# Respacing the steps of a graph kernel's build, with more of its work on GpSimd and in larger instructions

**Profiler page.** One profiled execution on the slowest core, in us unless ns is written; L12 is line 12 of the kernel. 1 busy time (PEld: TensorE's weight loads), 2 busy tenths in 40 slices (PEclk: granted clock), 3 DMA queues, 4 the chain that ended last, 5 costly groups with the idle time before them and its releaser, 6 DMA issues.

```text
span 415.9 us, 9070 instructions
## 1 busy us (share of the span) xinstructions
PE 316.8 (76%) x3457; PEld 281.7 (68%) x3457; DVE 304.3 (73%) x676; ACT 218.2 (52%) x640; POOL 143.5 (34%) x234
## 2 busy tenths in 40 slices
PE   1485829538668776888787989999984779999992
PEld 0243417337557665787786979999973769999981
DVE  5775696488869999999999541877777870876533
ACT  4138487985344644556565336555453315656342
POOL 1321553539996755666665200000010000000000
PEclk9999955656998999999999999999997969999998
DMA  4550000013320000200000000000000000000001
GB/s 117 132 159 1 2 0 0 3 26 81 104 78 0 2 2 2 4 3 3 2 2 2 2 2 1 2 2 2 2 1 2 0 2 2 12 14 15 8 13 28
DMA packets 21332, 8.63 MB, mean 21 GB/s; under 512 B 15030, under 2 KB 20762, under 8 KB 21284
## 3 DMA queue, kind: packets, MB, share of 16 engines
q1 hardware_dynamic: 17482, 5.06, 5.2%
q0 software_dynamic: 672, 2.14, 1.8%
q10 hardware_dynamic: 3130, 0.80, 0.9%
HBM read 5.92 MB, written 3.26 MB: 22 GB/s over the span
## 4 chain that ended last, share of the span: by engine, by line
DVE 41%; PE 40%; ACT 7%; issue 6%; POOL 3%; DMA 1%; SPq 0%; POOLq 0%; DVEq 0%; ACTq 0%
PE ps L1106 19%; DVE build_words L390 9%; DVE build_words L392 7%; DVE out_deg L601 5%; PE ps L1206 4%; PE ps L1207 3%; PE ps L1047 3%; POOL build_words L705 2%; ACT state L848 2%; PE ps L1082 2%; PE ps L1027 2%; PE ps L1032 2%; DVE counts L426 2%; PE ps L1191 1%; DVE first_words L437 1%
## 5 line engine op out<-in xcount | busy, mean ns | idle before, releaser
L705 POOL TENSOR_SCALAR build_words<-build_words 128x125 bf16<-128x125 bf16 x174 | 115.8, 698 | 94.5 <-PE ps L1047 73.1
L826 ACT ACTIVATE counts<-ps 128x900 bf16<-128x900 f32 x87 | 80.0, 920 | 78.3 <-PE ps L1047 78.3
L1106 PE MATMUL ps<-part_words,counts 125*128 125x192 bf16 x1250 | 115.8, 250 | 5.9 <-DVE part_words L551 4.2
L1047 PE MATMUL ps<-build_words 128*128 128x75 bf16 x1044 | 71.6, 237 | 61.9 <-DVE build_words L392 52.8
L1106 PEld LDWEIGHTS ps<-part_words,counts 125*128 125x128 bf16 x1250 | 107.6, 100 | 9.9 <-DVE part_words L551 4.4
L1047 PEld LDWEIGHTS ps<-build_words 128*128 128x128 bf16 x1044 | 59.8, 118 | 73.8 <-DVE build_words L392 58.7
L390 DVE TENSOR_TENSOR build_words<-ps,build_words 128x1250 bf16<-128x1250 bf16 x87 | 69.8, 802 | 7.2 <-PE ps L1047 6.8
L1082 PE MATMUL ps<-part_words,counts 125*128 125x192 bf16 x625 | 61.9, 251 | 0.0
L750 POOL COPY build_words<-state 125x272 f32<-125x272 f32 (+2 forms) x14 | 5.5, 393 | 153.3 <-PE ps L1193 153.3
L1082 PEld LDWEIGHTS ps<-part_words,counts 125*128 125x128 bf16 x625 | 54.7, 103 | 0.6
L601 DVE TENSOR_REDUCE out_deg<-counts 125x1 f32<-125x783 bf16 x60 | 53.4, 960 | 0.2
(11 more groups left out here) (146 smaller groups left out, 381.7 us busy)
## 6 DMA issues: line engine op xcount, KB each, us to landing
xs<-in_x ACTq DMA_DIRECT2D x1, 781.2 KB
kept_rows<-state SPq DMA_DIRECT2D x1, 781.2 KB
out<-xs SPq DMA_DIRECT2D x5, 125.0 KB
edge_pairs<-in_dst SPq DMA_DIRECT2D x1, 402.5 KB
edge_pairs<-in_edge_weight SPq DMA_DIRECT2D x1, 402.5 KB
edge_pairs<-in_dst SPq DMA_DIRECT2D x1, 402.0 KB
edge_pairs<-in_edge_weight SPq DMA_DIRECT2D x1, 402.0 KB
counts<-counts SPq DMA_DIRECT2D x2, 196.0 KB, 3.0
```

Source lines behind the costliest of these rows:

```text
L705: gp.tensor_scalar(hot_s[:, n % 2, w // J, 0:P, w % J], iota_s[:, 0:P, 0], key_s[:, GW * n + w:GW * n + w + 1], None, ALU.is_equal).then_i ...
L826: act(counts[:, :, GD * g:GD * (g + 1)].rearrange("p b (k n) -> p b k n", k=2), ps_win[g % 2][:, :, 0:HALF * KEYS].rearrange("p k (b n) -> ...
L1047: last = mm(o, hot_s[:, q, w // J, :, w % J], hot_k[:, q, w // J, :, w % J].rearrange("p (b d) -> p b d", b=NB), start=True, stop=True, sk ...
L1106: last = mm(ps_sum[K % 2][:, n, 0:PARTS], counts[0:P, s, k * P:k * P + 128], parts[(T + 1) % 2][0:P, s, :], start=(s == 0 and n % 2 == 0), ...
```

**Old kernel.**

| what | value |
| --- | --- |
| median of 3 runs | 422.98 us (417.92 to 424.03) |
| the profiled execution | 417.7 us, span 415.9 us |
| TensorE matmuls / weight loads | 316.8 us (76%) / 281.7 us (68%) |
| VectorE | 304.3 us (73%) |
| ScalarE | 218.2 us (52%) |
| GpSimd | 143.5 us (34%) |
| DMA | 8.63 MB, 22 GB/s to HBM over the span |

**Computes.**

```python
edge_index = jnp.stack([src, dst])
h = jnp.maximum(_layernorm(x, axis=-1), 0.0)
x = x + _L0_gnn_ref(h, edge_index, L0_gnn_W, L0_gnn_b)
h = jnp.maximum(_layernorm(x, axis=-1), 0.0)
x = x + _L1_gnn_ref(h, edge_weight1, src, dst, ...)
# L0: deg by src; dis = rsqrt(deg); w = -(dis[row] * dis[col])
#     relu(h @ W[0] + segment_sum(w * h[row], col) @ W[1] + b)
# L1: two rounds of
#     feat = concat([hv[dst], hv[src], he]); act = feat @ W_msg[t].T + b_msg[t]
#     a = segment_sum(act, dst); hv = gru_cell(a, hv, ...)
```

**Modification.** The steps become 8, 39 and 40 groups. GpSimd marks the rows of step 1 ahead of its first one-hots, and their sum stands ahead of group 0 on TensorE; step 2 is marked behind group 0. The lane sums of a step are cut in four, one behind each of four groups. The first normalisation, 75 ScalarE instructions of one block each before, becomes four VectorE instructions over all blocks and one ScalarE square. In round 0 the blocks are finished by four and not by two; the scaling of the sums and the two splits of the new state go from VectorE to GpSimd. The products of round 0 start at group 20, not 24. The diff, cut to its core:

```diff
-STEP_GROUPS = [6, 40, 41]
-FIRST = [0, 6, 46]
+STEP_GROUPS = [8, 39, 40]
+FIRST = [0, 8, 47]
...
+FOURS = [range(k, min(k + 4, NB)) for k in range(0, NB, 4)]
...
-SUMS_FROM = 24
+SUMS_FROM = 20
...
-UNIT_AT = [max(SUMS_FROM + u * 62 // 47, last_group_of(u // 2) + 2) for u in range(2 * (NB - 1))]
+UNIT_AT = [max(SUMS_FROM + u * (NGRP - 1 - SUMS_FROM) // 47, last_group_of(u // 2) + 2) for u in range(2 * (NB - 1))]
...
-FINISH_AT = [t + 5 if t < NGRP - 12 else t + 4 for t in TURN_AT[:-1]] + [TURN_AT[-1] + 2]
+FINISH_AT = [TURN_AT[2 * q + 1] + 3 + GAP[q] for q in range(NQ - 1)] + [TURN_AT[-1] + 2]
...
-        MARK, PICK, KEYS_AT, ROWS, LANES = [None, 0, 2], [None, 1, 4], [None, 5, 8], [None, 0, 3], [None, (1, 2), (5, 6)]
-        WT = [12, 13, 14, 15]
-        IDX = 5
...
-        LN_SUM, LN_MEAN, LN_SQUARE, LN_VAR, LN_ROOT, LN_END, LN_OUT = 1, 7, 7, 13, 13, 15, 15
-        ENDS, DEGREE = 9, 12
-        SPLIT = [18, 20]
+        ROWS_2, PICK, KEYS_AT, LANES = 0, [None, 1, 2], [None, 6, 10], [None, 1, 5]
+        WT = [13, 14, 15, 16]
+        IDX = 2
+        LN_MEAN, LN_CENTRE, LN_VAR, LN_ROOT, LN_OUT = 3, 4, 7, 7, 9
+        ENDS, DEGREE, DEGREE_ROOT, SCALES = 10, 13, 13, 15
+        SPLIT = 15
...
# VectorE
+            def read_first(n):
...
+                red(x1f[q][:, 0:m, F:], ps_first[q][0:P, 0:m, 0:PARTS].rearrange("p b (k f) -> p b f k", k=3),
+                    AX.X, ALU.add).then_inc(first_read, 1)
+
+            def finish_four(q, part):
+
+                gb, m = four(q), len(FOURS[q])
...
-                elif part == 3:
-                    v.wait_ge(hi_out, n + 1)
-                    tt(a, state[:, gb, 0:F], hi, ALU.subtract).then_inc(first_rest, 1)
-                else:
-                    v.wait_ge(mid_out, n + 1)
-                    tt(lo, a, mid, ALU.subtract).then_inc(first_parts, 1)
...
+                if g == ROWS_2:
+                    mark_rows(2)
...
+                    v.wait_ge(x_in, 16)
+                    link(red(lns[:, 0, :], xs[:, :, :], AX.X, ALU.add))
+                elif g == LN_CENTRE:
+                    stt(scaled, bc(lns[:, 0, :]), -1.0 / F, xs[:, :, :], ALU.mult, ALU.add).then_inc(ln_centred, 1)
                 elif g == LN_VAR:
...
+                    v.wait_ge(squared, 1)
+                    link(red(lns[:, 1, :], squares, AX.X, ALU.add))
+                    link(ts(lns[:, 2, :], lns[:, 1, :], 1.0 / F, EPS, ALU.mult, ALU.add))
...
+                elif g == LN_OUT:
...
+                    link(stt(state[:, :, 0:F], scaled, 0.0, bc(lns[:, 0, :]), ALU.max, ALU.mult))
# GpSimd
+            def mark_rows(j):
...
+                g.wait_ge(dve, at["last_of"])
+                for k in range(RT):
+                    i = gp.tensor_scalar(rows_buf[j][:, k, :], iota_w[:, w0:w0 + n], last_of[:, k:k + 1], None, ALU.is_gt)
+                i.then_inc(rows_marked[j], 1)
...
+            def scale_first(n):
...
+                gp.tensor_tensor(xh, xh, ndis[:, gb].unsqueeze(2).broadcast_to([P, m, F]), ALU.mult).then_inc(first_x1, 1)
+
+            def split_four(q, part):
...
+                if part == 3:
+                    g.wait_ge(hi_out, q + 1)
+                    gp.tensor_tensor(a, state[:, gb, 0:F], hi, ALU.subtract).then_inc(first_rest, 1)
+                else:
+                    g.wait_ge(mid_out, q + 1)
+                    gp.tensor_tensor(lo, a, mid, ALU.subtract).then_inc(first_parts, 1)
...
+            mark_rows(1)
             g.wait_ge(hot_tables, 3)
...
# ScalarE
+                if g == LN_CENTRE:
+                    a.wait_ge(ln_centred, 1)
+                    act(squares, scaled, ACT.Square).then_inc(squared, 1)
...
# TensorE
-            sum_lanes(0, 0)
-            sum_lanes(0, 1)
+            for part in range(2):
+                for half in range(2):
+                    sum_lanes(0, half, part)
+            sum_rows(1)
...
+                if g == ROWS_2:
+                    sum_rows(2)
                 for j in range(1, STEPS):
...
+                    if LANES[j] <= g < LANES[j] + 4:
+                        sum_lanes(j, (g - LANES[j]) // 2, (g - LANES[j]) % 2)
```

More of the change, by code:

```diff
@@ L39 @@
 ACC = F + 2
-G0 = 2
-PAIRS = [range(k, min(k + G0, NB)) for k in range(0, NB, G0)]
-NT = len(PAIRS)
+PAIRS = [range(k, min(k + 2, NB)) for k in range(0, NB, 2)]
+FOURS = [range(k, min(k + 4, NB)) for k in range(0, NB, 4)]
+NT, NQ = len(PAIRS), len(FOURS)
 CHUNKS = [slice(0, 13), slice(13, NB)]
-SUMS_FROM = 24
+SUMS_FROM = 20
+FIRST_WORDS = 2 * 2 * 2 * F + 2 * P + 2 * 4 * F + 2 * 4 * F + 20
 def last_group_of(k):
     return min(NGRP - 1, (P * k + 127) // GD)
-UNIT_AT = [max(SUMS_FROM + u * 62 // 47, last_group_of(u // 2) + 2) for u in range(2 * (NB - 1))]
+UNIT_AT = [max(SUMS_FROM + u * (NGRP - 1 - SUMS_FROM) // 47, last_group_of(u // 2) + 2) for u in range(2 * (NB - 1))]
 X1_AT = [UNIT_AT[2 * t[-1] + 1] + 3 for t in PAIRS[:-1]] + [NGRP + 3]
 TURN_AT = [a + 1 for a in X1_AT[:-1]] + [X1_AT[-2] + 5]
-GAP = [2 if t < NGRP - 12 else 1 for t in TURN_AT]
-FINISH_AT = [t + 5 if t < NGRP - 12 else t + 4 for t in TURN_AT[:-1]] + [TURN_AT[-1] + 2]
+GAP = [2 if TURN_AT[min(2 * q + 1, NT - 1)] < NGRP - 12 else 1 for q in range(NQ)]
+FINISH_AT = [TURN_AT[2 * q + 1] + 3 + GAP[q] for q in range(NQ - 1)] + [TURN_AT[-1] + 2]
 STEPS_END = FINISH_AT[-1] + 4 * GAP[-1] + 1
@@ L118, in build_program @@
         tab_d, tab_s, tab_d2, tab_s2 = (late(b, 1104, RT * ROW, FP16) for b in range(3, 7))
-        rows_buf = [late(slice(7, 14), lo, GW * n, FP16) for lo, n in zip((1104, 1180, 1664), STEP_GROUPS)]
+        rows_buf = [late(slice(7, 14), lo, GW * n, FP16) for lo, n in zip((1104, 1204, 1676), STEP_GROUPS)]
         pick_2 = late(slice(7, 14), 2160, GW * STEP_GROUPS[0], FP16)
@@ L122, in build_program @@
         lane_1 = late(5, 2004, 984, F32)
-        negw = late(6, 2004, NWIN, FP16)
         iota_w = late(14, 1104, NWIN, FP16)
         row_of = late(15, 1104, NWIN, FP16)
-        square = late(11, 2240, 2 * F, F32, parts=P)
-        he_junk = [late(7 + d, 2240, 2 * ROW, BF16) for d in range(D)]
+        he_junk = [late(7 + d, 2260, 2 * ROW, BF16) for d in range(D)]
         he_rows = [late(14 + k, 2108, 8 * ROW, F32) for k in range(NHB)]
@@ L140, in build_program @@
         g_rows = g_(NB * F, parts=P).rearrange("p (b f) -> p b f", f=F)
+        negw = part_words[:, 0, 0:NWIN // 2].bitcast(FP16)
+        squares = part_words[0:P, 0, NWIN // 2:NWIN // 2 + NB * F].rearrange("p (b f) -> p b f", f=F)
         parts = [part_words[:, k, :].bitcast(BF16).rearrange("p (b f) -> p b f", f=PARTS) for k in range(2)]
@@ L148, in build_program @@
         wihT = p_(2 * 3 * F).rearrange("p (t k) -> p t k", t=2)
-        f_ = Carve(first_words[:, :], 2 * G0 * 2 * F + 2 * P + 2 * G0 * F + 3 * G0 * F + 4 * G0)
-        x1f = [f_(G0 * 2 * F, parts=P).rearrange("p (b f) -> p b f", f=2 * F) for _ in range(2)]
+        f_ = Carve(first_words[:, :], FIRST_WORDS)
+        x1f = [f_(2 * 2 * F, parts=P).rearrange("p (b f) -> p b f", f=2 * F) for _ in range(2)]
         xTf = [f_(P) for _ in range(2)]
[L153 to L156, removed]
+        prod = [f_(4 * F, parts=P).rearrange("p (b f) -> p b f", f=F) for _ in range(2)]
+        u0 = f_(4 * F, parts=P).rearrange("p (b f) -> p b f", f=F)
+        sq0 = f_(4 * F, parts=P).rearrange("p (b f) -> p b f", f=F)
+        u0 = [u0] * (NQ - 1) + [sq0[:, 3:4]]
+        stat0 = f_(4 * 5, parts=P).rearrange("p (k b) -> p k b", k=4)
+        stat_of = lambda q: stat0[:, :, 0:4] if q < NQ - 1 else stat0[:, :, 4:5]
         junk = first_words[0:P, 0:DC // 8 + 1].bitcast(BF16)[:, 0:DC // 4]
@@ L206, in build_program @@
         dst_table, src_scaled, src_table = sem("dst_table"), sem("src_scaled"), sem("src_table")
-        rows_marked, rows_summed, rows_out = sem("rows_marked"), sem("rows_summed"), sem("rows_out")
+        rows_marked = [sem(f"rows_marked{j}") for j in range(STEPS)]
+        rows_summed, rows_out = sem("rows_summed"), sem("rows_out")
         picks_made, lanes_summed, lanes_out = sem("picks_made"), sem("lanes_summed"), sem("lanes_out")
@@ L223, in build_program @@
         kept, restored = sem("kept"), sem("restored")
-        first_sums, first_state, first_x1 = sem("first_sums"), sem("first_state"), sem("first_x1")
+        first_sums, first_read = sem("first_sums"), sem("first_read")
+        first_state, first_x1 = sem("first_state"), sem("first_x1")
         first_turned, first_turn_out = sem("first_turned"), sem("first_turn_out")
@@ L295, in pair, with four @@
             return slice(PAIRS[n][0], PAIRS[n][-1] + 1)
-        def pair_of(k):
-            return k // G0
+        def four(q):
+            return slice(FOURS[q][0], FOURS[q][-1] + 1)
         def step_windows(j):
@@ L428, in sum_weights @@
                     accum_out=he_acc[0:m, D * k + d:D * k + d + 1]).then_inc(he_summed, 1)
-            def first_to_x1(n):
-                gb, m, q = pair(n), len(PAIRS[n]), n % 2
-                xh = x1f[q][:, 0:m, F:]
+            def read_first(n):
```

(180 more changed lines are left out.)

42 lines of the change are left out of this document (15 added, 27 removed).

**Estimate beforehand.** VectorE was taken as the build's limit with GpSimd next, while before that every engine waits in turn; 6 (prologue) + 14 (steady build) - 3 (GpSimd waits) = 17 us off 421 gave 404 us, range 393 to 415.

**Effect.** The kernel now needs 4.8% less time.

The changed kernel takes 400.49 us (median of four runs, 400.15 to 401.00) against 420.52 us before (417.92 to 424.03 beside it): ratio 0.952, 95% interval 0.943 to 0.961. Its profiled execution took 400.15 us, span 398.3 us, so the two traces differ by 17.6 us.

A forecast was written before the change was run, and what follows sets the result against it.

The forecast's parts named there:

- the prologue: Everything up to the first products: respacing and large normalisation together were put at a net gain of 6 us.
- the steady build: VectorE-bound stretch of 8 to 9 pairs: each pair saves 0.93 us handed to GpSimd and about 0.7 more, 14 us.
- 3 given back by GpSimd: Build: GpSimd takes on about 10 us of passes, nearly up to VectorE's load; waits in its order cost 3 us.
- the strongest way to a slower kernel: GpSimd marks and splits slowly, its one-hots queue, TensorE stalls each group: 429 us; slower by over 2% given 0.06.
- the ninth group 8 us earlier: Prologue: GpSimd marking one step and spaced lane sums remove much first idle time, ninth group some 8 us earlier.
- The price of the four new VectorE passes: Prologue: normalising in large instructions gives VectorE four passes over 1,600 elements, about 7.8 us by estimate.
- not much more: Prologue: VectorE idle time the four passes can fill from 50 to 120 us barely exceeds their 7.8 us cost.
- marking one step on GpSimd and spacing the lane sums: Prologue: the two together take out much of the first idle time, where keys wait for lane sums on TensorE.
- The sums on TensorE after the build do not change: Stretch behind the build: TensorE's sums there were put at no change, adding nothing to the total.

**Why the prediction was right, and which of its steps missed.**

The forecast was 404 us (393 to 415) as 6 us from the prologue, 14 from the steady build and 3 given back by GpSimd. The kernel went from 420.5 to 400.5 us. The total held, and in part by luck: of the 17.7 us that the traces gain, the prologue brought 5.1 us more than forecast, while the steady build brought 1.8 us less and the stretch behind it, put at no change, lost 2.6 us.

**The main cause: VectorE paces the build from its first groups on, and the change takes away its idle time first and its work later.** Up to group 24 VectorE's idle time fell from 30.6 to 11.5 us although its work rose by 8.0 us (65.5 to 73.5); from group 24 to the end of the build its work fell by 11.3 us (123.34 to 112.08) and the stretch by 9.2. TensorE's waits before the end of the build show it too: those for VectorE's one-hots fall, and those for GpSimd's, which the forecast named as the strongest way to a slower kernel, grow by only 1.6 us. Before, then after (total us, times, longest):

```profile
PE ps L1047 <- DVE build_words L392: 52.8, 34, 4.6
PE ps L1047 <- POOL build_words L705: 7.7, 7, 1.9
```

```profile
PE ps L1066 <- DVE build_words L397: 33.5, 23, 6.5
PE ps L1066 <- POOL build_words L705: 9.3, 10, 1.8
```

One part at a time was put back in the changed kernel. With the old spacing (steps of 6, 40 and 41 groups, step 1 marked by VectorE behind group 0, lane sums cut in two) it took 410.5 us, 10.0 more; with the blocks finished in pairs, all on VectorE, 405.8 us, 5.3 more; with the old normalisation 403.9 us, 5.5 more than the 398.4 us of the changed kernel with its products started at group 24, as there. The earlier start of the products takes 2.1 us away from the gain. These sum to 18.7 us of the 20.0; by the spans of the traces they are 6.8, 4.5, 6.1 and -1.5, 15.9 us of the 17.6.

**Prologue, 6 us forecast, 11.1 us in the traces at group 24: mis-sized.** The gain of respacing was right: the forecast put the ninth group 8 us earlier, and with the old normalisation put back it starts at 38.0 us against 46.0 before. The price of the four new VectorE passes was near: 7.8 us forecast (7.9 by the proportion of its own row), 1.80 to 1.83 us each, 7.2 us in all. What failed was the step that the idle time which the passes can fill from 50 to 120 us is "not much more" than they cost, so that normalising in large instructions would cost 2 us on balance. In the trace of before VectorE is idle for 16.4 of these 70 us (busy 53.56), twice that price. The waits tell more: VectorE stood 5.7 and 2.1 us for ScalarE's block-by-block normalisation and its square root at a place where all later work hung on the result. The new passes stand behind groups 3, 4, 7 and 9, and VectorE waits for nothing of the normalisation any more. So this part earned 5.5 us. The earlier products hide some of the prologue's gain: with products from group 24 that group starts at 82.3 us and not at 85.0, 13.8 us sooner than before.

**Respacing: right, but not for the reason that GpSimd helps.** The forecast named "marking one step on GpSimd and spacing the lane sums" together. With the marking on VectorE and all else kept, the kernel took 399.5 us, 1 us less (equal spans in the traces). The gain is order: row sums and lane sums run well ahead of the pick or the keys that need them, where VectorE had waited 8.1 and 2.8 us. The first step's size, the earlier row sums and the cut lane sums were put back only together, so what each brings was not shown.

**Steady build, 14 - 3 = 11 us forecast, 9.2 us in the traces: right in mechanism, sizes slightly off.** VectorE's work fell by 11.3 us, not 14. The forecast added up durations, and these did fall by 14.9 us in that stretch (141.9 to 127.0, summed over its instructions). But VectorE's instructions overlap in the trace (a one-hot pass of 0.81 us is followed by the next 0.73 us after its start), so busy time fell by less. The weight sums, beside more work on GpSimd, took 1.7 us more, without which both would have fallen further. GpSimd took 12.7 us for the handed-over passes (forecast about 10) and the idle time of VectorE rose by 2.1 us (forecast 3). Of the two ways to save VectorE's work, only one lasted: with the scaling and splits back on VectorE, and fours kept, the kernel took 405.2 us, hardly less than with pairs (405.8 us).

**"The sums on TensorE after the build do not change": wrong.** The products for destination block 5, by when those for blocks 0 to 4 are done, started 20.8 us after the build's end and not 18.2. A four becomes ready later as a whole than its first pair did, so TensorE stands still for 3.96 us and then has 45 products where 29 were left before. With the blocks finished in pairs, all on VectorE, the distance was 17.7 us, and 29 products were left. Its granted clock in the changed kernel:

```profile
219.40:223.30 3.90, 0.00 (x0) 0.00 (x0) 2.80 (x12) 1.39 (x5) 1.30 (x2) 1.00 0.00 0
223.30:225.30 2.00, 1.97 (x15) 1.90 (x16) 0.09 (x1) 0.51 (x2) 1.10 (x4) 0.60 0.00 0
225.30:227.30 2.00, 2.00 (x15) 1.92 (x14) 0.79 (x1) 0.00 (x0) 1.45 (x3) 0.55 0.00 0
227.30:229.30 2.00, 2.00 (x27) 1.99 (x25) 0.17 (x1) 0.18 (x2) 0.00 (x0) 1.00 0.00 0
```

Behind the idle stretch the clock was near its 1.2 GHz level for 4 us: the 45 products took 5.54 us, where at full clock, by an estimate from the 29 in 2.57 us, they would take 4.0. So of the 2.6 us more products left are 1.4 and the clock 1.5, and the last products could start 0.4 us sooner after the end of the build (15.0 us against 15.4).

**Left open.** The medians differ by 20.0 us, the traces by 17.6. The executions of the kernel before lie between 417.9 and 424.2 us, those with the old steps alone put back between 407.0 and 411.6, while each kernel with the new steps stays within 2.4 us of itself. The traced executions of these two were at the low end of their ranges, so what the longer ones lose was not seen.

**What to carry to other kernels.**

Find the engine that paces a stage, and part its idle time from its work: idle time goes by putting producers far enough ahead in every engine's order, work goes by handing it to an engine with room, and each has its own ceiling. Judge extra passes on the pacing engine by the waits that they replace, not by the idle share of a slice. Larger instructions save time inside the stage but delay its last results, which speaks for smaller ones in the last few blocks, whose consumer is waiting (no run here tried it). Start extra work on a second engine only where it does not hold up the pacing one.

**What the runs showed of the hardware that was not expected.**

GpSimd took 1.67 us on average (1.44 to 2.45) to compare 468 fp16 elements per partition with a scalar, VectorE 0.34 us alone, and while GpSimd did so two VectorE passes over 896 elements went from 0.63 us to 0.83 and 0.87. The Trainium skill, "SBUF — State Buffer", section "Who interferes with whom", says that GpSimd's ports are the second pair of VectorE's and that `tensor_scalar` can contend for it. The trace agrees that these were slowed; the section also says that the loser blocks for the other's whole instruction, and here the loss was 0.2 us beside instructions of 1.5 to 1.8 us. A VectorE pass with two inputs in SBUF over as many elements (L480) took 1.08 us beside GpSimd and 1.09 us without it. There GpSimd paid: its instruction beside that pass took 2.45 us, where four of the other six took 1.44 to 1.52, so the loss was about the length of the pass. It was the same in all five traces in which GpSimd marks rows.

Later in the build VectorE's larger one-hot pass (L390 before, L395 after) took 802 ns on average in both traces, but the weight sums, with two inputs in SBUF, became slower. Before and after:

```profile
L426 DVE SCALAR_TENSOR_TENSOR counts<-counts,small 128x256 bf16<-128x256 int32 x24 | 11.6, 484 | 0.0
```

```profile
L430 DVE SCALAR_TENSOR_TENSOR counts<-counts,small 128x256 bf16<-128x256 int32 x24 | 13.3, 554 | 0.0
```

They took 485 ns where blocks were finished in pairs and 500 ns where they were finished in fours, all on VectorE, and 535 to 554 ns in every kernel with the scaling and splits on GpSimd. So this price, 1.7 us in the changed kernel, goes with GpSimd's added work; how it comes about is not shown.
